# First stage of a metaformer layer: 192 channels laid out as 128 + 64 rows in place of 96 + 96

## The edit

The 192 channels are laid out as 128 + 64. The second 64 stand twice in xt's middle tile: their high part on partitions 0 to 63 (hz is zero there, and the subtraction leaves the value rounded), their low part on 64 to 127. So x high of channels 0 to 127, the mixed tile, and x low of channels 0 to 127 are three tiles in place of four, and a product takes five matmuls in place of six (the score products and all eight y tiles of a batch). For the mixed tile the factor matrices hold the rows of the second 64 channels in both halves of the partitions. The transposes, the u products and the small tiles are over 128 rows; the copy of the second half from PSUM, nmean and etr are written by two or three instructions in place of one. At the start the small tiles that are repeated take 14 loads, issued by ScalarE, where 6 were issued by SyncE.

```diff
--- before.py
+++ after.py
@@ -107,34 +107,35 @@
...
-                sel_t = sb("sel_t", [HC, 2, T])
-                thr = sb("thr", [HC, K, F])
+                sel_t = sb("sel_t", [P, 2, T])
+                thr = sb("thr", [P, K, F])
-                xr = sb("xr", [HC, 2, N])
-                junk = sb("junk", [HC, N], f16)
-                qs = sb("qs", [HC, 2, 18])
+                xr = sb("xr", [P, 2, N])
+                junk = sb("junk", [P, N], f16)
+                hz = sb("x_high_or_zero", [P, N], f16)
+                qs = sb("qs", [P, 2, 18])
-                xt = sb("xt", [HC, 2, 2, 2, N], f16)
+                xt = sb("xt", [P, 2, 3, N], f16)
...
@@ -143,12 +144,12 @@
                 esm = sb("esm", [T, 1])
                 erc = sb("erc", [T, 1])
                 et = sb("et", [T, T])
-                etr = sb("etr", [T, 2, HT, F])
-                er = sb("er", [HC, 2, 16])
-                kf = sb("kf", [HC, 2, K, T, F])
-                kx = sb("kx", [HC, 2, 2, 2, KC], f16)
-                klf = sb("klf", [HC, 2, P])
-                kl = sb("kl", [HC, 2, 2, 2, P], f16)
+                etr = sb("etr", [T, NT + 8, F])
+                er = sb("er", [P, 2, 16])
+                kf = sb("kf", [P, 2, K, T, F])
+                kx = sb("kx", [P, 2, 4, KC], f16)
+                klf = sb("klf", [P, 2, P])
+                kl = sb("kl", [P, 2, 4, P], f16)
                 mh = sb("mh", [112, 2, 512], f16)
                 lrt = sb("lrt", [112, N], f16)
                 yt = sb("yt", [P, 4, 2, KC], f16)
@@ -180,10 +181,8 @@
                     def _(sp):
                         sp.dma_start(xf[:, 0], x_b[0]).then_inc(s_x[0], 16)
                         sp.dma_start(ua[:, :, :], a["ua"].rearrange("(t p) c -> p t c", p=P)).then_inc(s["c"], 16)
-                        for dst, src in ((ident, "ident"), (lrm, "lrm"), (sel_t, "sel_t"), (sel_u3, "sel_u3"), (sel_f, "sel_f"),
-                                         (thr, "thr"), (w2r, "w2r"), (w3r, "w3r"), (iw, "iw"), (be, "be"), (vet, "vet")):
-                            d = dst[:, :, :] if len(dst.shape) == 3 else dst[:, :]
-                            sp.dma_start(d, a[src]).then_inc(s["c"], 16)
+                        for dst, src in ((ident, "ident"), (lrm, "lrm"), (iw, "iw"), (be, "be"), (vet, "vet")):
+                            sp.dma_start(dst[:, :], a[src]).then_inc(s["c"], 16)
                         sp.dma_start(xf[:, 1], x_b[1]).then_inc(s_x[1], 16)
 
                         def step(i, par, p, load):
@@ -218,6 +217,9 @@
                         nc.gpsimd.memset(amax[:, :], 0.0).then_inc(s_rootc, 1)
                         nc.gpsimd.memset(klf[:, :, :], 0.0).then_inc(s_rootc, 1)
                         nc.gpsimd.memset(rg[:, :], 0.0).then_inc(s_rootc, 1)
+                        nc.gpsimd.memset(hz[0:C - P, :], 0.0).then_inc(s_rootc, 1)
+                        nc.gpsimd.memset(sel_t[0:C - P, 1, :], 0.0).then_inc(s_rootc, 1)
+                        nc.gpsimd.memset(sel_u3[0:C - P, 1, :], 0.0).then_inc(s_rootc, 1)
                         nc.gpsimd.memset(sgt[:, :], 0.0).then_inc(s_rootc, 1)
                         pool.wait_ge(s["aA"], 4)
                         nc.gpsimd.partition_all_reduce(am_all[:, 0:4], amax[:, 0:4], P, ABSMAX).then_inc(s["allA"], 1)
@@ -238,7 +240,7 @@
                                                         ALU.mult, ALU.add).then_inc(s["v"], 1)
                                 pool.wait_ge(s["v"], 2 * i + h + 1)
                                 pool.wait_ge(s["xth"], 2 * i + 2)
-                                nc.gpsimd.tensor_tensor(xt[:, par, 1, h], xr[:, h, :], xt[:, par, 0, h], ALU.subtract).then_inc(s["xtl"], 1)
+                                nc.gpsimd.tensor_tensor(xt[:, par, 2 - h], xr[:, h, :], (xt[:, par, 0], hz[:, :])[h], ALU.subtract).then_inc(s["xtl"], 1)
 
                         x_low(0, 0)
                         pool.wait_ge(s["aB"], 1)
...
@@ -361,21 +363,21 @@
                             for h in range(2):
                                 nc.vector.tensor_scalar(klf[:, h, 0:48], w2r[:, :], er[:, h, 12:13], None, ALU.mult).then_inc(s["klf"], 1)
                             nc.vector.tensor_scalar(klf[:, :, 64:112].rearrange("p h (g u) -> p h g u", g=4),
-                                                    er[:, :, 0:12].unsqueeze(2).broadcast_to([HC, 2, 4, T]),
+                                                    er[:, :, 0:12].unsqueeze(2).broadcast_to([P, 2, 4, T]),
                                                     w3r[:, 0:1], None, ALU.mult).then_inc(s["klf"], 1)
 
                             wait(dve, s["kh"], p)
                             wait(dve, s["kl"], p)
                             for h in range(2):
-                                nc.vector.tensor_tensor(kf[:, h], er[:, h, 0:12].unsqueeze(1).unsqueeze(3).broadcast_to([HC, K, T, F]),
-                                                        thr[:, :, :].unsqueeze(2).broadcast_to([HC, K, T, F]), ALU.mult).then_inc(s["kf"], 1)
+                                nc.vector.tensor_tensor(kf[:, h], er[:, h, 0:12].unsqueeze(1).unsqueeze(3).broadcast_to([P, K, T, F]),
+                                                        thr[:, :, :].unsqueeze(2).broadcast_to([P, K, T, F]), ALU.mult).then_inc(s["kf"], 1)
                             dve.wait_ge(s["klh"], p + 1)
-                            nc.vector.scalar_tensor_tensor(kl[:, pp, 1], klf[:, :, :], K_UP, kl[:, pp, 0], ALU.mult,
+                            nc.vector.scalar_tensor_tensor(kl[:, pp, 2:4], klf[:, :, :], K_UP, kl[:, pp, 0:2], ALU.mult,
                                                            ALU.subtract).then_inc(s["kll"], 1)
                             meanwhile()
                             dve.wait_ge(s["kh"], p + 1)
-                            nc.vector.scalar_tensor_tensor(kx[:, pp, 1], kf[:, :, :, :, :].rearrange("p h k u o -> p h (k u o)"), K_UP,
-                                                           kx[:, pp, 0], ALU.mult, ALU.subtract).then_inc(s["kl"], 1)
+                            nc.vector.scalar_tensor_tensor(kx[:, pp, 2:4], kf[:, :, :, :, :].rearrange("p h k u o -> p h (k u o)"), K_UP,
+                                                           kx[:, pp, 0:2], ALU.mult, ALU.subtract).then_inc(s["kl"], 1)
 
                         def step(i, par, p, d):
                             first = isinstance(i, int) and i == 0
@@ -390,9 +392,10 @@
 
                                     dve.wait_ge(s["q"], i + 1)
                                     wait(dve, s["sq"], 2 * i)
-                                    nc.vector.tensor_scalar(nmean[:, :], p_s[0:HC, 0:P]
-                                                            .rearrange("p (h c) -> p h c", h=2)[:, :, 17], -1.0 / N,
-                                                            None, ALU.mult).then_inc(s["nmean"], 1)
+                                    nc.vector.tensor_scalar(nmean[:, 0:1], p_s[:, 17:18], -1.0 / N, None, ALU.mult).then_inc(s["nmean"], 1)
+                                    for to in (slice(0, C - P), slice(C - P, P)):
+                                        nc.vector.tensor_scalar(nmean[to, 1:2], p_s[C - P:P, 64 + 17:64 + 18], -1.0 / N, None,
+                                                                ALU.mult).then_inc(s["nmean"], 1)
                                 if later:
                                     cheb_max(2 * par, d)
 
...
@@ -469,8 +472,8 @@
                             lr_low(p, 0)
                             dve.wait_ge(s["et"], i + 1)
                             wait(dve, s["erep"], i)
-                            nc.vector.tensor_copy(etr[:, :, :, :].rearrange("p h t f -> p (h t) f"),
-                                                  et[:, :].unsqueeze(2).broadcast_to([T, T, F])).then_inc(s["etr"], 1)
+                            nc.vector.tensor_copy(etr[:, 0:T, :], et[:, :].unsqueeze(2).broadcast_to([T, T, F])).then_inc(s["etr"], 1)
+                            nc.vector.tensor_copy(etr[:, T:16, :], et[:, 8:T].unsqueeze(2).broadcast_to([T, T - 8, F])).then_inc(s["etr"], 1)
                             lr_low(p, 1)
                             if second:
                                 for t in range(NT):
@@ -511,23 +514,27 @@
 
                         def x_high(par, h):
 
-                            nc.scalar.activation(xt[:, par, 0, h], xr[:, h, :], ACT.Identity, scale=rs[:, h:h + 1],
-                                                 bias=nmr[:, h:h + 1]).then_inc(s["xth"], 1)
+                            q = slice(0 if h == 0 else C - P, P)
+                            nc.scalar.activation((xt[:, par, 0], hz[:, :])[h][q], xr[q, h, :], ACT.Identity, scale=rs[q, h:h + 1],
+                                                 bias=nmr[q, h:h + 1]).then_inc(s["xth"], 1)
 
                         def x_copy(i, r):
 
                             act.wait_ge(s["tr"], 4 * i + r + 1)
                             h, q = r // 2, r % 2
```

(130 more changed lines are left out.)

6 lines of the change are left out of this document (3 added, 3 removed).

## The program it belongs to

```python
# _L0_conv_ref, of x after a layer norm over its 1024 nodes (_ln_c); B, N, T, F, K = 16, 1024, 12, 16, 3
xp = jnp.transpose(x, (0, 1, 3, 2))
lhs_t = jnp.einsum('bnft,n->btf', xp, U1) @ U2
rhs_t = jnp.einsum('f,bnft->bnt', U3, xp)
E = jnp.einsum('tu,buv->btv', Ve, jax.nn.sigmoid(jnp.einsum('btn,bnu->btu', lhs_t, rhs_t) + be))
E = jax.nn.softmax(E, axis=1)
x_tat = jnp.einsum('bnft,btu->bnfu', xp, E)
lhs_s = jnp.einsum('bnft,t->bnf', x_tat, W1) @ W2
rhs_s = jnp.einsum('f,bnft->btn', W3, x_tat)
S = softmax(einsum('nm,bmv->bnv', Vs, sigmoid(einsum('bnt,btm->bnm', lhs_s, rhs_s) + bs)), axis=1)
rhs_c = jnp.einsum('kij,bij,bift->kbjft', cheb, S, x_tat)
out = jax.nn.relu(jnp.einsum('kbjft,kfo->bjot', rhs_c, Theta))
# x = x + out, then x = x + ffn(_ln_t(x)), a mixture of LoRA experts over 1024 dimensions
```

## Where the time went without the edit

| | |
|---|---|
| time, median of 3 | 3234.38 us (3233.83 to 3242.53) |
| span of the profiled execution | 3231.0 us |
| PE busy / PEld busy | 3017.4 us (93%) / 2020.4 us (63%) |
| DVE / ACT / POOL busy | 2024.3 us (63%) / 1329.4 us (41%) / 607.2 us (19%) |
| y matmuls (L608) | 1536, 62.9 to 451.8 us, 208.9 us busy |
| lr matmuls (L595) | 192, 57.4 us busy |
| mean granted clock | 0.973; in 200 to 320 us 0.94 to 0.96 |

### One profiled run, no edit

One profiled execution on the slowest core, in us unless ns is written; L12 is line 12 of the kernel. 1 busy time (PEld: TensorE's weight loads), 2 busy tenths in 40 slices (PEclk: granted clock), 3 DMA queues, 4 the chain that ended last, 5 costly groups with the idle time before them and its releaser, 6 DMA issues. The chain is left out here.

```text
span 3231.0 us, 58526 instructions
## 1 busy us (share of the span) xinstructions
PE 3017.4 (93%) x22672; PEld 2020.4 (63%) x22672; DVE 2024.3 (63%) x2661; ACT 1329.4 (41%) x1666; POOL 607.2 (19%) x444
## 2 busy tenths in 40 slices
PE   5899969999999999999999999999999999399899
PEld 4566646666666666666666666666666666255555
DVE  3777756665666666666666666666666666565653
ACT  3566644444444444444444444444444444211111
POOL 2232311111111111111111111111111111024233
PEclk9899989999999999999999999999999999699999
DMA  6444341212121221212121221212122120312111
GB/s 229 176 144 153 142 146 43 72 45 68 47 69 46 67 65 49 76 42 73 42 72 40 75 70 47 69 46 70 45 71 72 43 72 26 98 54 65 58 58 40
DMA packets 154115, 241.07 MB, mean 75 GB/s; under 512 B 16857, under 2 KB 98905, under 8 KB 153522
## 3 DMA queue, kind: packets, MB, share of 16 engines
q1 hardware_dynamic: 151202, 216.65, 20.7%
q0 software_dynamic: 2704, 21.18, 1.7%
HBM read 171.71 MB, written 66.06 MB: 74 GB/s over the span
## 5 line engine op out<-in xcount | busy, mean ns | idle before, releaser
L979 PE MATMUL p_b<-vt_split,sig 128*128 128x512 f16 x6144 | 1350.8, 380 | 4.4 <-POOL sig L817 4.4
L979 PEld LDWEIGHTS p_b<-vt_split,sig 128*128 128x128 f16 x6144 | 602.0, 98 | 703.8 <-issue 4.9
L1006 PEld LDWEIGHTS p_d<-y_split,p_split 128*128 128x128 f16 x9216 | 766.4, 98 | 34.3 <-issue 4.0
L1006 PE MATMUL p_d<-y_split,p_split 128*128 128x192 f16 x9216 | 783.8, 246 | 3.8 <-DVE p_split L862 3.8
L862 DVE TENSOR_TENSOR p_split<-p_k,p_split 128x1024 f16<-128x1024 f32 x384 | 596.0, 1577 | 72.3 <-ACT p_split L915 72.3
L852 DVE SCALAR_TENSOR_TENSOR p_k<-cheb,fac,p_c 128x1024 f32<-128x1024 f32 x384 | 478.6, 1274 | 8.0 <-PE p_c L989 8.0
L922 ACT ACTIVATE e_t<-p_b,nmx,fac 128x1024 f32<-128x1024 f32 x128 | 154.2, 1205 | 691.4 <-DVE nmx L871 691.4
L842 DVE SCALAR_TENSOR_TENSOR z<-p_a,fac,bs_tile 128x512 f32<-128x512 f32 x256 | 180.4, 746 | 404.1 <-PE p_a L967 398.6
L915 ACT ACTIVATE p_split<-p_k 128x1024 f16<-128x1024 f32 x384 | 389.8, 1046 | 23.9 <-DVE p_k L852 7.2
L817 POOL TENSOR_TENSOR sig<-z,sig 128x1024 f16<-128x1024 f32 x128 | 272.9, 2132 | 670.6 <-ACT sig L909 670.6
L823 POOL TENSOR_TENSOR x_tile<-conv,x_res 128x192 f32<-128x192 f32 x128 | 75.8, 593 | 1296.3 <-ACT conv L930 1296.3
(11 more groups left out here) (163 smaller groups left out, 1982.3 us busy)
## 6 DMA issues: line engine op xcount, KB each, us to landing
bs_tile<-in_bs SPq DMA_DIRECT2D x128, 512.0 KB, 3.6
y_scratch<-yt SPq DMA_DIRECT2D x128, 288.0 KB, 2.1
y_split<-y_scratch SPq DMA_DIRECT2D x128, 288.0 KB, 4.7
xf<-in_x SPq DMA_DIRECT2D x16, 768.0 KB, 5.0
cheb<-in_cheb POOLq DMA_DIRECT2D x3, 4096.0 KB, 24.4
x_res<-in_x SPq DMA_DIRECT2D x128, 96.0 KB, 2.0
x_scratch<-x_tile SPq DMA_DIRECT2D x128, 96.0 KB, 1.6
x<-x_scratch SPq DMA_DIRECT2D x64, 192.0 KB, 3.2
```

The lines of the kernel that those rows point to most:

```text
L979: last = nc.tensor.matmul(p_b[:, 512 * c:512 * c + 512], sig[:, j % 2, w, t], vt[:, m, t, 512 * c:512 * c + 512], start=(t == 0 and w == 0 ...
L1006: last = nc.tensor.matmul(p_d[:, j % 2, 0:C], pkx[:, w, k, t], yx[:, t, m, k * C:(k + 1) * C], start=(t == 0 and k == 0 and w == 0 and m = ...
```

## A guess before measuring

First-stage batches were taken as not set by TensorE throughout, with y products waiting for kx behind ScalarE's copies. Ten full-clock and six half-clock batches gave 11 + 2 = 13 us more: 3247 us, range 3230 to 3262.

## On the chip

Change in run time: +1.6%.

The changed kernel takes 3287.03 us (median of 4, 3281.53 to 3295.74) against 3234.46 us: ratio 1.0164, interval 1.0148 to 1.0181. It is slower by 52.6 us. The profiled execution (3294.0 us) is the longest of the four.

What follows compares the result with a forecast made beforehand.

Steps and rivals of the forecast that it cites:

- the savings of TensorE are mostly off the path: First stage: of 2.7 us a batch saved in matmuls (43 us over 16), most doesn't shorten the batch; y products start when kx is ready.
- A full-clock step longer by 1.1 us: First stage: net cost of one batch at full clock, forecast for ten batches, 11 us in all.
- The copies were counted at 1.1 us: First stage: ScalarE's two copies of the second half become four, +1.1 us ahead of kx and the sums of squares.
- The two u products: First stage: stationary tiles of u products and transposes grow from 96 to 128 columns, estimated +0.3 to 0.6 us a batch.
- The first y tile: First stage, before the softmax chain: forecast to give back about 0.27 us from its fewer matmuls.
- The fourth y tile: First stage, called tile 3 in the forecast: to give back about 0.27 us before the softmax chain.
- the second copy of etr: End of a first-stage batch: etr gets a second copy, about +0.2 us, while GpSimd's work keeps its length.
- Six batches at half clock, 0.3 us each: First stage, half clock during score products: matmuls save 0.8 us, kx has room, so only about +0.3 us; six batches, 2 us.
- The second stage is as before: Second stage: forecast to keep its time, adding nothing to the predicted loss.
- The strongest way to the other side: First stage: clock stays full, ScalarE's copies hide, 1 us a batch saved, about 3218 us; faster overall had 0.15.

## Looking back

### Why the prediction of a small loss was too small

The forecast was slower, 3247 us (3230 to 3262); the kernel took 3287 us, 52.6 us more than before, not 13. The direction was right, and so was the reason given for it. The sum fell short in three places: the price of a full-clock step, the number of steps with half clock, and the second stage.

**The main cause.** The change makes the chain that sets a step of the first stage longer. A step is one batch. The copy of the second 64 channels out of PSUM is needed on two ranges of partitions, so ScalarE makes four instructions of two. They stand ahead of kx, the factors that the y products wait for, and ahead of the sums of squares, which the rest of the step waits for. With those two further copies alone put into the kernel before, it was slower by 20 us (ratio 1.0067) and a full-clock step went from 23.29 to 24.77 us. With them alone taken out of the changed kernel, so that the 64 channels no longer stood twice, it was 19 us faster (1.0164 to 1.0105) and the step went from 25.65 to 24.16 us. So of the 52.6 us they are 19 to 20, the largest single part that the runs set apart. TensorE's saving is real (1.64 to 1.40 us a y tile) and turns into waiting: a full-clock step has 20.15 us of matmuls in place of 21.29, and 5.5 us idle in place of 2.0.

**That the savings of TensorE are mostly off the path: right.** The y products started when kx was ready, before and after; their wait for it grew from 0.23 to 1.40 us in a step at full clock.

**A full-clock step longer by 1.1 us: mis-sized, it was 2.36 us.** The copies were counted at 1.1 us. On the chain they cost 1.50 us: from the start of the first one to ScalarE's kx it was 0.97 us for two and 2.47 us for four, so a copy of the split kind took 0.62 us of the chain, one of the other kind 0.49. The two u products (small matmuls over x, whose stationary tiles grew from 96 to 128 columns) and the transposes were counted at 0.3 to 0.6 us. The u products alone took 0.40 us more each (1.46 to 1.86), and both stand on the chain, the first with 0.43 us and the second with 0.40 us. The Trainium skill, "TensorE: Matmul & The Clock Gate", section "LDWEIGHTS (loading the stationary operand)", has a load's time go with its columns and not with its contraction rows. The trace agrees in both: 16 loads of 96 columns took 1.48 us and of 128 columns 1.88 us, while the loads of the y tiles, 128 columns each, took 0.11 us over 96 rows and over 128 (twelve in 1.34 us, ten in 1.09 us). The first y tile gave nothing back, where 0.27 us were counted. Its eviction by VectorE stands behind the first operations of the reciprocal square root; those had moved by the 1.94 us of the sums of squares, so they became last. The fourth y tile gave back 0.24 us, about as counted, and the second copy of etr cost 0.10 us, where 0.2 were counted. With 0.04 and 0.13 us that stay unexplained, the timelines give 0.43 + 1.50 + 0.04 - 0.24 + 0.40 + 0.13 + 0.10 = 2.36 us. Over 13 steps that is 31 us.

**Six batches at half clock, 0.3 us each: the number was wrong, and the price too low.** The forecast took the share of steps with TensorE at 1.2 GHz as given. In the trace of before, six of the 13 steps from the third on had a stretch at half clock, 34 us in all; in the changed kernel eleven had, 89 us in all. That such a step loses less was right in part: with a mean clock of 0.87 it took 25.81 to 25.91 us before and 26.33 to 26.82 us after, 0.4 to 1.0 us more, but with 0.93 it took 24.17 to 24.41 us before and 25.97 us after, 1.6 to 1.8 us more. The 13 steps took 0.66 us more than full-clock steps on average before (23.93 against 23.27), and 1.27 us more after (26.92 against 25.65): 8 us of the first stage. The start added 3 us and the last step gave back 1 us; 31 + 8 + 3 - 1 = 41 us, the first stage's part. How strong this effect can be was seen when the kernel before was given five matmuls for six and nothing else: a full-clock step got shorter (22.82 us), TensorE was at half clock for 148 us, and the first stage got 27.7 us longer. It isn't the count of matmuls: with a sixth put back into the changed kernel, it was still at half clock for 89 us. In every kernel whose full-clock steps could be read, more half clock went with more idle time of TensorE in them than before, but not in proportion: 3.8 us idle went with 148 us at half clock, 5.5 us with 89 us. Which wait decides stays open.

**"The second stage is as before": wrong.** It took 22.1 us more in the profiled execution, with its code untouched. The first stage's code has 108 matmuls fewer, and the second stage's instructions lie that much earlier in TensorE's stream. Then nine of the passes of its loop have a second wait of TensorE for its own instructions (8.2 us in all), and the stage has 31 us at half clock in place of 10. With 108 small, unused matmuls behind the first stage of the changed kernel, the time from the first to the last logits matmul (the large products of the second stage) fell from 2301.9 to 2277.2 us (before: 2280.6), the waits were gone, and the kernel was at 1.0129 of before in place of 1.0164. That is 11 us, with intervals that just touch; the medians are 18 us apart. The same padding did the same to the stage in the kernel before with five matmuls (2302.2 to 2277.8 us). In all kernels run, those with six matmuls or the padding had no such wait, and those with five and no padding all had it. The Trainium skill, "Runtime: NRT & Kernel Launch", section "Instruction fetch mechanics", says that instructions are fetched in blocks and that a taken branch to one that isn't loaded makes the engine wait. A wait at each loop pass (13, 28.5 us in all, before) fits that. That blocks are the reason for the second wait was not tested, only that the place of the code is.

**The strongest way to the other side**, full clock and hidden copies at 3218 us, didn't come: the clock was at half more often, and the copies weren't hidden in any full-clock step read.

### What to carry to other kernels

Ahead of trading matmuls for a layout, find what TensorE waits for in a full-clock step: where the wait ends with a copy by another engine, a further copy instruction costs its whole length (here 0.59 us over 64 partitions, 0.60 us over 128) and the matmul saved gives only idle time. Price the loop body at full and at half clock, and don't take the share of half clock as given: here it rose in every kernel in which TensorE waited more in a step. When a stage that wasn't touched changes its time, look at the waits on "issue" at its loop's ends, and pad the code to its old length before blaming the work of the change.

### What the runs showed of the hardware beyond that

- Taking two matmuls out of each y tile and one out of each score sum of the kernel before, with nothing else changed, cost 39 us of 3238. With the code padded to its old length it was still 33 us slower than the kernel before (ratio 1.0103), with TensorE at half clock for 163 us in place of 34. The waits of TensorE that the profile shows in a full-clock step of the kernel without the padding were only 0.2 to 1.2 us each. The Trainium skill, "TensorE: Matmul & The Clock Gate", section "A second HAM failure mode: psum-queue depth-cycling", tells of a clock that swings when TensorE idles briefly and often between groups of matmuls. The trace without padding agrees, with 148 us at half clock in place of 34; that the brief waits are the cause was not tested by themselves.
- 128 contraction rows cost a matmul no more than 96: ten of 288 columns took 1.40 us at 128 rows in the changed kernel, and also 1.40 us at 96 rows in the kernel before with five matmuls.
- ScalarE's copy of 512 float32 columns out of PSUM took 0.57 to 0.60 us over 32, 64, 96 and 128 partitions alike.
- VectorE's small copy to etr (192 elements on 12 partitions) takes 0.24 us at the least, in a step where GpSimd's subtraction was over before it, and 1.7 to 1.8 us in the steps where the subtraction runs, ending just behind it, in both kernels.
